# Recommendation tower on one core: the b tile removed, one second-layer product and one first-layer product split into rounded and rest parts, new orders

**Profile.** How to read it: one execution, slowest core, us unless ns; L and a number is a source line. 1 busy time by engine, 2 the same in 40 slices (tenths; PEclk the granted TensorE clock), 3 DMA queues, 4 the chain that set the end, 5 groups by cost and what they waited for, 6 DMA issues and landing times.

```text
span 2203.3 us, 24806 instructions
## 1 busy us (share of the span) xinstructions
PE 2137.9 (97%) x8428; PEld 1436.0 (65%) x8428; DVE 1888.2 (86%) x1950; ACT 1586.0 (72%) x1816; POOL 1875.6 (85%) x1052
## 2 busy tenths in 40 slices
PE   0999999999999999999999999999999999999999
PEld 0566666666666666666666666666666666666665
DVE  2889899889998899888898889988898888998882
ACT  1776777777776777767777777777777778777663
POOL 7888898898998899888898889889898887777772
PEclk9999999999999999999999999999999999999999
DMA  3667767677666776677766686677776676666662
GB/s 80 161 148 168 182 150 154 144 187 168 150 150 151 181 169 150 148 164 167 165 151 147 167 189 143 150 155 175 169 160 145 149 184 162 146 142 144 151 140 55
DMA packets 113200, 339.33 MB, mean 154 GB/s; under 512 B 22641, under 2 KB 23409, under 8 KB 110130
## 3 DMA queue, kind: packets, MB, share of 16 engines
q0 software_dynamic: 47360, 226.53, 51.4%
q1 hardware_dynamic: 65714, 111.22, 15.7%
HBM read 11.56 MB, written 0.00 MB: 5 GB/s over the span
## 4 chain that ended last, share of the span: by engine, by line
PE 95%; POOL 1%; DMA 1%; DVE 1%; issue 1%; ACT 1%; SPq 0%
PE misc L405 20%; PE acc L414 20%; PE acc L422 20%; PE acc L415 20%; PE ybank L400 5%; PE acc L480 5%; POOL emb L289 1%; PE misc L466 1%; PE misc L488 1%; PE misc L458 1%; PE ybank L380 1%; DMA xr<-xr 1%; DVE raw L643 1%; PE misc L380 0%; ACT xr L563 0%
## 5 line engine op out<-in xcount | busy, mean ns | idle before, releaser
L313 POOL TENSOR_TENSOR low<-raw,high 128x1024 fp32r<-128x1024 f32 (+1 forms) x512 | 1424.2, 2785 | 149.1 <-PE acc L422 114.9
L558 ACT CAST high<-raw 128x1024 fp32r<-128x1024 f32 (+1 forms) x512 | 565.4, 1152 | 311.9 <-DVE raw L643 307.1
L643 DVE TENSOR_TENSOR raw<-ybank,xr 128x1024 f32<-128x1024 f32 (+1 forms) x512 | 671.9, 1353 | 21.1 <-DMA xr<-xr 9.5
L414 PE MATMUL acc<-high,w2h 128*128 128x512 f32 x1152 | 516.4, 448 | 0.0
L405 PE MATMUL misc<-whole,w1t 128*128 128x512 f32 x1024 | 484.0, 595 | 0.0
L643 DVE TENSOR_TENSOR sums<-ybank,xr 128x1536 f32<-128x1536 f32 x256 | 447.4, 1748 | 9.5 <-DMA minus<-sums 8.3
L415 PE MATMUL acc<-high,w2l 128*128 128x512 f32 x1152 | 454.3, 394 | 0.0
L556 ACT ACTIVATE minus<-sums 128x1536 fp32r<-128x1536 f32 x256 | 381.4, 1490 | 3.6 <-PE acc L422 0.5
L647 DVE TENSOR_TENSOR whole<-ybank,bsb 128x512 f32<-128x512 f32 x512 | 328.7, 683 | 54.3 <-ACT bsb L576 51.4
L422 PE MATMUL acc<-low,w2h 128*128 128x512 f32 x1152 | 354.9, 416 | 0.0
L307 POOL DMA_DIRECT2D minus<-sums x256 | 281.8, 1101 | 77.7 <-PE acc L415 66.4
(11 more groups left out here) (75 smaller groups left out, 1852.5 us busy)
## 6 DMA issues: line engine op xcount, KB each, us to landing
minus<-sums POOLq DMA_DIRECT2D x256, 768.0 KB, 6.8
xr<-xr SPq DMA_DIRECT2D x128, 224.0 KB
xr<-xr SPq DMA_DIRECT2D x128, 192.0 KB
xr<-xr SPq DMA_DIRECT2D x128, 160.0 KB, 2.5
emb<-neg POOLq DMA_DIRECT2D x16, 1024.0 KB, 6.8
xr<-xr SPq DMA_DIRECT2D x128, 96.0 KB, 2.4
xr<-xr SPq DMA_DIRECT2D x128, 64.0 KB
emb<-land SPq DMA_DIRECT2D x7, 1024.0 KB, 4.6
```

The source lines that it names most:

```text
L313: nc.gpsimd.tensor_tensor(rest_of(k), product_of(k), round_of(k).bitcast(F32), ALU.subtract)\
L414: nc.tensor.matmul(psum, weights[:, w, :], round_of(k)[:, i, :], start=first and i == 0, stop=False)
L558: nc.scalar.copy(round_of(k), product_of(k)).then_inc(s_round[k], 1)
L643: nc.vector.tensor_tensor(product_of(k), y, x, ALU.mult).then_inc(s_product[k], 1)
```

**Starting point.**

| | before |
|---|---|
| median of 3 runs | 2205.6 us |
| profiled execution, its own time | 2205.06 us |
| its span | 2203.3 us |
| PE busy | 2137.9 us (97%), 8428 instructions |
| DVE busy | 1888.2 us (86%), 1950 instructions |
| POOL busy | 1875.6 us (85%) |
| ACT busy | 1586.0 us (72%) |
| chain that ended last, by engine | PE 95%, POOL, DMA, DVE, ACT and issue 1% each |
| largest wait of PE | 49.4 us, once, for the first gathered rows |
| DMA, mean | 154 GB/s |

**Reference program.**

```python
def _cin_layer(h, h0, W, b):
    Wr = W.reshape(W.shape[0], Hn, Mn)
    x = jnp.einsum('bhd,bmd,ohm->bod', h, h0, Wr) + b[None, :, None]
    return jax.nn.relu(x)
h0 = inputs                                  # 1024 x 32 x 64, gathered
x1 = _cin_layer(h0, h0, W1, b1)              # 128 outputs from 32 x 32 pairs
next_hidden, direct1 = x1[:, :64], x1[:, 64:]
direct2 = _cin_layer(next_hidden, h0, W2, b2)  # 128 outputs from 64 x 32 pairs
z = jnp.sum(jnp.concatenate([direct1, direct2], axis=1), axis=-1)
h = jnp.concatenate([z, dense_ctx], axis=1)
h = jnp.maximum(h @ W_top1 + b_top1, 0.0)
h = jnp.maximum(h @ W_top2 + b_top2, 0.0)
y = h @ W_top3
```

**Patch.** The `b` tile, its selection matmul and its copy to SBUF are gone. ScalarE copies `y` tile 0 to `ysame`, and SyncE's queue turns that into `yrot`. First-layer products are now `y` tile 0 times `yrot`, and `y` tiles 1 to 3 times `ysame`. The first of them is split: ScalarE rounds it (`qhigh`), VectorE forms the rest (`qlow`), and TensorE takes it with three matmuls of the rounded type. The product of `y` tile 0 and copy 0 becomes group `W`, split in the same way, its rest formed by VectorE. The pairs missing from the tiles are now 32 squares, which ScalarE writes three times with its Square function in place of VectorE's product and ScalarE's two copies. The second relu moves from ScalarE into VectorE's sum as a maximum with -b2, and 16 times b2 is added at the first sum of a tile. The orders on PE, ACT, DVE and POOL are new; `sel` loses a tile and the second-layer weights are loaded by one DMA. The fields' layout and the weights follow.

```diff
-GROUP_YX = (((1, 2, 3), (0,)), ((1, 2, 3), (1,)), ((1,), (2, 3)), ((2,), (2, 3)), ((3,), (2, 3)), ((0,), (1, 2, 3)))
+GROUP_YX = (((1, 2, 3), (0,)), ((1, 2, 3), (1,)), ((1,), (2, 3)), ((2,), (2, 3)), ((3,), (2, 3)), ((0,), (1, 2, 3)),
+            ((0,), (0,)))
+L1_WITH = (None, 1, 2, 3)
...
+            def turn_y(c):
+                sp.wait_ge(s_ysame, c + 1)
+                sp.dma_start(yrot[0:P - TURN, :], ysame[TURN:P, :]).then_inc(s_yrot, 16)
+                sp.dma_start(yrot[P - TURN:P, :], ysame[0:TURN, :]).then_inc(s_yrot, 16)
...
# GpSimd: order A, B, X, gathers, Y, E, Z becomes A, B, Y, Z, X, E, gathers
...
# TensorE, one chunk
+            def use_q_round():
+                pe.wait_ge(s_qround, c + 2)
+                nc.tensor.matmul(misc[:, :], wqh[:, :], qhigh[:, :], start=False, stop=False)
+                nc.tensor.matmul(misc[:, :], wql[:, :], qhigh[:, :], start=False, stop=False)
+            def use_q_rest():
+                pe.wait_ge(s_qrest, c + 2)
+                nc.tensor.matmul(misc[:, :], wqh[:, :], qlow[:, :], start=False, stop=True).then_inc(s_l1sum, 1)
...
-                nc.tensor.matmul(misc[:, :], sel[:, YS, :], stack[:, 1 - parity, :],
-                                 start=True, stop=True).then_inc(s_bgen, 1)
...
-                nc.tensor.matmul(before, w2w[:, :], whole[:, YS, :], start=False, stop=False).then_inc(s_wused, 1)
...
# end of TensorE's chunk
                 make_y(1, 2)
-                use_l1(0)
+            if live(c - 1):
+                use_rest(c - 1, X)
+            if live(c + 1):
+                use_l1(1)
                 if live(c):
                     pe.wait_ge(s_product[Z], c + 1)
                 make_y(1, 3)
-            if live(c - 1):
-                use_rest(c - 1, X)
-            if live(c + 1):
-                for j in range(1, YS):
-                    use_l1(j)
-            if live(c - 1):
-                use_rest(c - 1, E)
+                use_q_round()
+                use_l1(2)
+                use_l1(3)
+                use_q_rest()
+            if live(c):
+                use_round(c, Y)
+            if live(c - 1):
+                use_rest(c - 1, Z)
...
# ScalarE, one chunk
-                nc.scalar.activation(sum2, sum2, ACT.Relu, bias=bias2[:, :]).then_inc(s_relu2, 1)
...
-                nc.scalar.copy(bsb[:, 1 - parity, :], misc[:, :]).then_inc(s_b, 1)
+                y0 = ytile(0, 1 - parity)
+                nc.scalar.copy(ysame[:, :], y0).then_inc(s_ysame, 1)
+                for to in (raw16, p16[again16, :], p16[high16, :]):
+                    nc.scalar.activation(to, y0[0:FIELDS, :], ACT.Square).then_inc(s_raw16, 1)
+            if live(c):
+                round_part(c, W)
                 round_part(c, A)
-                for to in (again16, high16):
-                    nc.scalar.copy(p16[to, :], raw16).then_inc(s_high16, 1)
                 round_part(c, B)
+                round_part(c, Y)
+            if live(c + 1):
+                act.wait_ge(s_l1, (c + 1) * YS + 1)
+                nc.scalar.copy(qhigh[:, :], whole[:, 0, :]).then_inc(s_qround, 1)
+            if live(c):
+                round_part(c, Z)
...
# VectorE, one chunk
-                nc.vector.tensor_tensor(whole[:, YS, :], ytile(0, 1 - parity), xr[:, 1 - parity, 0, :], ALU.mult).then_inc(s_whole, 1)
+                nc.vector.tensor_tensor(rest_of(W), product_of(W), round_of(W).bitcast(F32), ALU.subtract).then_inc(s_rest[W], 1)
...
-                    nc.vector.tensor_tensor(z2[:, :], sum2, z2[:, :], ALU.add).then_inc(s_z2, 1)
-            if live(c + 1):
-                dve.wait_ge(s_b, c + 2)
-                make_l1(0)
-                nc.vector.tensor_tensor(raw16, ytile(0, 1 - parity)[EXTRA_Y, :], bsb[EXTRA_B, 1 - parity, :], ALU.mult)\
-                  .then_inc(s_raw16, 1)
+                    nc.vector.scalar_tensor_tensor(z2[:, :], sum2, floor2[:, :], z2[:, :], ALU.max, ALU.add).then_inc(s_z2, 1)
+            if live(c):
+                dve.wait_ge(s_x, 2 * c + 2)
+                product(c, W, parity)
+                product(c, A, parity)
             if live(c):
                 dve.wait_ge(s_rot1, (c + 1) * ROT_DONE)
                 product(c, B, parity)
...
-                for k in (X, Y, Z):
-                    product(c, k, parity)
-            if live(c + 1):
-                for j in range(1, YS):
-                    make_l1(j)
+                product(c, X, parity)
+                product(c, Y, parity)
+            if live(c + 1):
+                make_l1(0)
+                make_l1(1)
+            if live(c):
+                product(c, Z, parity)
+            if live(c + 1):
+                make_l1(2)
+                make_l1(3)
+                dve.wait_ge(s_qround, c + 2)
+                nc.vector.tensor_tensor(qlow[:, :], whole[:, 0, :], qhigh[:, :].bitcast(F32), ALU.subtract).then_inc(s_qrest, 1)
             if live(c):
                 product(c, E, parity)
```

More of the change, by code:

```diff
@@ L35 @@
 TURN = 16
-Y_TURN = (((0, 7), (0, 6), (1, 5), (1, 15)), ((1, 8), (0, 12), (0, 15), (1, 3)),
[3 rows of a table removed]
-B_TURN = ((0, 6), (1, 3), (0, 15), (1, 0), (0, 12), (1, 13), (0, 0), (1, 14))
-EXTRAS = 24
-EXTRA_Y, EXTRA_B = slice(0, EXTRAS), slice(32, 32 + EXTRAS)
-GROUP_YX = (((1, 2, 3), (0,)), ((1, 2, 3), (1,)), ((1,), (2, 3)), ((2,), (2, 3)), ((3,), (2, 3)), ((0,), (1, 2, 3)))
-A, B, X, Y, Z, E = range(6)
+Y_TURN = (((0, 10), (0, 9), (0, 2), (0, 5)), ((1, 3), (0, 11), (1, 9), (0, 6)),
[3 rows of a table added]
+L1_WITH = (None, 1, 2, 3)
+GROUP_YX = (((1, 2, 3), (0,)), ((1, 2, 3), (1,)), ((1,), (2, 3)), ((2,), (2, 3)), ((3,), (2, 3)), ((0,), (1, 2, 3)),
+            ((0,), (0,)))
+A, B, X, Y, Z, E, W = range(7)
 GROUPS = len(GROUP_YX)
@@ L52 @@
 BY_DMA = (A, E)
-BY_POOL = (B, X, Y, Z)
+BY_ENGINE = (B, X, Y, Z, W)
 SLOT, W_AT = {}, {}
-for of in (BY_DMA, BY_POOL):
+for of in (BY_DMA, BY_ENGINE):
     room = 0
@@ L60 @@
         room += GROUP_SIZE[k]
-DMA_TILES, POOL_TILES = (sum(GROUP_SIZE[k] for k in of) for of in (BY_DMA, BY_POOL))
-SPLITS = DMA_TILES + POOL_TILES
+DMA_TILES, ENGINE_TILES = (sum(GROUP_SIZE[k] for k in of) for of in (BY_DMA, BY_ENGINE))
+POOL_TILES = ENGINE_TILES - GROUP_SIZE[W]
+SPLITS = DMA_TILES + ENGINE_TILES
 ROT_DONE = 16 * 2
@@ L126, in dlrm_tower @@
         identb = sb("identb", [P, P], BF16)
-        sel = sb("sel", [PARTS * FIELDS, YS + 1, P], BF16)
+        sel = sb("sel", [PARTS * FIELDS, YS, P], BF16)
         w1t = sb("w1t", [P, YS + 1, CIN])
         w16 = sb("w16", [P, CIN], F32R)
+        wqh = sb("wqh", [P, CIN], F32R)
+        wql = sb("wql", [P, CIN], F32R)
+        qhigh = sb("qhigh", [P, N], F32R)
+        qlow = sb("qlow", [P, N], F32R)
+        second = sb("second", [FIELDS, 1])
         w2h = sb("w2h", [P, SPLITS, CIN], F32R)
@@ L132, in dlrm_tower @@
         w2n = sb("w2n", [P, DMA_TILES, CIN], F32R)
-        w2w = sb("w2w", [P, CIN])
         bias2 = sb("bias2", [P, 1])
+        floor2 = sb("floor2", [P, 1])
+        bias2s = sb("bias2s", [P, 1])
         stack = sb("stack", [PARTS * FIELDS, 2, N], BF16)
-        again16, low16, high16 = (slice(at, at + EXTRAS) for at in (32, 64, 96))
+        again16, low16, high16 = (slice(at, at + FIELDS) for at in (32, 64, 96))
         p16 = sb("p16", [P, N], F32R)
-        bsb = sb("bsb", [P, 2, N])
+        ysame = sb("ysame", [P, N])
+        yrot = sb("yrot", [P, N])
         xr = sb("xr", [P, 2, XS, N])
@@ L143, in dlrm_tower @@
         raw = sb("raw", [P, POOL_TILES, N])
-        high = sb("high", [P, POOL_TILES, N], F32R)
-        low = sb("low", [P, POOL_TILES, N], F32R)
+        high = sb("high", [P, ENGINE_TILES, N], F32R)
+        low = sb("low", [P, ENGINE_TILES, N], F32R)
         z1 = sb("z1", [P, N])
@@ L155, in dlrm_tower @@
         ysb = land[0:1, :, :].rearrange("p f d -> p (f d)")[:, 0:NB]
-        h1, h2 = whole, bsb
+        h1 = whole
+        h2 = land.rearrange("p f d -> p (f d)")[:, NB:NB + MT2 * N].rearrange("p (k n) -> p k n", n=N)
         def flat(tiles):
@@ L163, in dlrm_tower @@
         head_rest = [raw[:, i, :].rearrange("p (f d) -> p f d", f=FIELDS) for i in range(2)]
-        sel32 = flat(raw[0:PARTS * FIELDS, 2:4, :])[:, 0:(YS + 1) * P].rearrange("p (j n) -> p j n", n=P)
+        sel32 = flat(raw[0:PARTS * FIELDS, 2:4, :])[:, 0:YS * P].rearrange("p (j n) -> p j n", n=P)
         ybank = ctx.enter_context(nc.psum_tensor("ybank", [P, YS + 1, N], F32))
@@ L176, in product_of @@
         def product_of(k):
+            if k == W:
+                return whole[:, YS:YS + 1, :]
             return (sums if k in BY_DMA else raw)[:, SLOT[k], :]
@@ L206, in dlrm_tower @@
         s_stack = sem("s_stack")
-        s_bgen = sem("s_bgen")
-        s_b = sem("s_b")
+        s_ysame = sem("s_ysame")
+        s_yrot = sem("s_yrot")
         s_y = sem("s_y")
         s_raw16 = sem("s_raw16")
-        s_high16 = sem("s_high16")
         s_p16 = sem("s_p16")
         s_l1 = sem("s_l1")
+        s_qround = sem("s_qround")
```

(161 more changed lines are left out.)

13 lines of the change are left out of this document (2 added, 11 removed), and 6 rows, old and new, of the table Y_TURN.

**Estimate beforehand.** TensorE, busy all the time, was taken as the bound: 0.55 us off a 16.4 us chunk, 70 us in 128 chunks, gives 2135 us. About 17 us lost to delays makes 2152 us, range 2132 to 2198.

**Effect.** The kernel now needs 32.9% more time.

The changed kernel takes 2931.9 us (median of 4 runs, 2927.9 to 2932.49) against 2205.85 us before: 1.3287 times as long, with a 95% interval of 1.3264 to 1.331. It is 726 us slower.

What follows compares the result with a forecast made beforehand.

Steps and rivals of the forecast that it cites:

- TensorE's gain: TensorE, per chunk: two plain products (1.72 us) and the b selection (0.23 us) go, six rounded matmuls (1.40 us) come; 0.55 us saved.
- The step that failed: VectorE, per chunk: loses the missing-pairs product (0.70 us), gets two rests of about 0.70 us; needs 15.4 of 15.85 us.
- keeps its 14.7 us: GpSimd, per chunk: its busy time stays at 14.7 us after the change.
- The strongest way to slower: VectorE a closed ring, first-layer sum through products, rests and back; waits 1.3 us a chunk, 2244 us; slower overall 0.14.
- The quarter of the gain: TensorE waits where gathers or accumulating DMAs delay a turn: a quarter of the gain lost, about 17 us.

**Why the prediction was wrong.**

It forecast 2152 us (2132 to 2198), 0.81 for faster; the kernel takes 2931.9 us.

- TensorE's gain. The forecast was two float32 products replaced by six rounded matmuls and one selection dropped: 0.55 us off a chunk of 16.4 us. This held. With both new rests reading one input from PSUM, and nothing else of order or size changed, chunks 3 to 8 of a tile, away from the handover to the next tile's rows, took 15.9 us, and in a stretch of 54 us of the last tile TensorE was busy all the time at a granted clock of 1.00.
- The step that failed: VectorE "gets two rests of about 0.70 us, so it needs 15.4 us in a chunk". The 0.70 us came from the old subtraction `p<-misc,p`, whose input `misc` is in PSUM. The new rests, `qlow<-whole,qhigh` and `low<-whole,high`, read both inputs from SBUF, as no other operation of VectorE's loop did. They took 4.64 and 1.50 us on average, together (593.8 + 192.1) us against 87.2 + 87.9 us with one input in PSUM: 611 us more of VectorE's time.
- The main cause of the outcome is thus that VectorE's subtractions with two SBUF inputs are blocked while GpSimd runs its own tensor instructions. Moving one input of each to PSUM took the time from 2931.9 to 2263.8 us, 668 of the 726 us. One subtraction a chunk added to the kernel before took 0.68 us with an input in PSUM (2206.5 us in all, the time of before) and 1.68 us with both in SBUF (2224.3 us, one run).
- The page "SBUF — State Buffer" of the Trainium skill, section "Who interferes with whom", states that a VectorE instruction with two SBUF inputs contends with a GpSimd instruction that reads SBUF, and that one with at most one SBUF input, outside the two-port modes, does not. The trace agrees: 4.64 against 0.68 us for the same place in the order. With that rule in hand the names in the profile's rows, `misc` against `whole` and `qhigh`, were enough to see the danger.
- That GpSimd "keeps its 14.7 us" a chunk was taken as harmless. Its busy time did stay (1867.1 us after 1875.6 us), but its new order puts up to four rests behind each other, 10.80 us without a gap, and TensorE's last matmul of the first-layer sum hangs on `qlow`. TensorE then waited 418.8 us for it and lost clock in the pauses: 0.89 granted in the stretch where it had been 1.00.
- The strongest way to slower named a closed ring through VectorE, with waits of 1.3 us a chunk, most of them for the turned copies of `xr` or for `yrot`, and 2244 us. Those were not the waits that cost the time: VectorE waited 30.3 us in all for turned copies and 0.9 us for `yrot`.
- The quarter of the gain set aside for delays, about 17 us, was too small even without the blocked rests. With these taken out the kernel was 58 us slower than before, as the handover to the next tile cost about 101 us in chunks 9, 10 and 12 of the first seven tiles. In chunk 9 ScalarE waited for the moved rows, 41.9 us in all: with GpSimd's gathers put earlier this wait was gone and chunk 9 took 17.6 us in place of 22.1 us, but GpSimd's rests became late (2422.7 us). In chunks 10 and 12 VectorE waited for the turned copies of `xr`, 61.2 us over the whole kernel against 9.5 us before; these turns were under way together with the transfer of the next tile's negated rows. Whether that transfer delays them isn't settled.

**What to carry to other kernels.**

A duration may be carried from one row to a new operation only if its operands lie in the same memories: read the names before the mean. Before a VectorE operation with two SBUF inputs goes into a loop in which GpSimd computes, find the longest run of GpSimd's tensor instructions without a gap, for that is what the operation can cost (here up to 11.17 us in place of 0.69 us). A blocked instruction shows as busy time with a wide spread, not as idle time, so look at the shortest, median and longest of its line; and when two operations can meet the same run, taking one of them out only moves the wait to the other.

**What the runs showed of the hardware.**

- The blocked subtraction did not slip in between two GpSimd instructions: it ended 0.55 or 0.56 us after the last of a run of one (3.74 us), two (6.13 us), three (7.13 us) or four (10.80 us). The section "SBUF: two separate sides" of "SBUF — State Buffer", in the Trainium skill, says that whoever starts first has the shared pair "for the whole instruction"; here the wait went on past the first instruction, through up to four that followed each other at once, and for such a run the measurement decides. A gap of 0.32 us was enough to end it, and so was a gather next in GpSimd's order.
- The order of the starts decides who waits. In the changed kernel twelve of the new rests that overlap a rest of GpSimd's kept their 0.68 or 0.69 us, and all twelve had begun first; the 140 that waited had all begun after it. GpSimd's rest is the one that waits when VectorE has begun: two of its rests took 5.32 us when they began together with W's rest, and 4.74 us when they began 0.57 us after it.

```profile
722.34 0.69 DVE L690 TENSOR_TENSOR low<-whole,high 128x512 fp32r<-128x512 f32 x1
722.91 4.74 POOL L326 TENSOR_TENSOR low<-raw,high 128x1024 fp32r<-128x1024 f32 x2 [3.55 <-PE acc L443]
...
2577.26 0.69 DVE L690 TENSOR_TENSOR low<-whole,high 128x512 fp32r<-128x512 f32 x1
2577.26 5.32 POOL L326 TENSOR_TENSOR low<-raw,high 128x1024 fp32r<-128x1024 f32 x2 [3.97 <-PE acc L443]
```

- On average GpSimd's rests hardly felt the other side: with the SBUF subtraction added to the kernel before, its 128x1024 rests took 2.62 us, and 2.55 us with the PSUM one.
